# Linear attention with channels-first keys and queries rotated before their product

**Profiler page.** The page is one execution under the profiler, slowest core; times in us unless marked ns, Lnnn a source line. Parts: engine busy times, 40 slices in busy tenths (PEclk is TensorE's granted clock), DMA queues, the critical chain, the costliest instruction groups (busy, mean ns, idle before and its releaser), DMA issues. The chain is left out here.

```text
span 2058.5 us, 46086 instructions
## 1 busy us (share of the span) xinstructions
PE 1714.7 (83%) x14912; PEld 1193.0 (58%) x14912; DVE 1350.0 (66%) x4112; ACT 1229.4 (60%) x2906; POOL 1113.5 (54%) x1932
## 2 busy tenths in 40 slices
PE   4989999978796888779699988799778887879984
PEld 2668888867343444344355555599733444448984
DVE  3468888845673655467677786365578778756554
ACT  2346666654463777746366655678535666567863
POOL 3146656543354556436666658555366665443574
PEclk9989999999797999989799999899858899899998
DMA  6664000000002000000000000145200000013544
GB/s 144 106 178 115 1 1 1 1 1 1 1 1 52 1 2 2 1 1 1 1 2 2 2 3 33 52 132 142 74 9 17 9 9 4 15 41 87 133 115 125
DMA packets 110966, 83.25 MB, mean 40 GB/s; under 512 B 16701, under 2 KB 101806, under 8 KB 110607
## 3 DMA queue, kind: packets, MB, share of 16 engines
q1 hardware_dynamic: 102316, 63.05, 12.6%
q0 software_dynamic: 8416, 17.29, 2.7%
HBM read 51.78 MB, written 31.12 MB: 40 GB/s over the span
## 5 line engine op out<-in xcount | busy, mean ns | idle before, releaser
L2163 ACT ACTIVATE a2prob<-PS 128x512 f32<-128x512 f32 x256 | 143.9, 597 | 96.6 <-PE PS L1892 96.6
L1638 DVE TENSOR_REDUCE a2mx<-PS 128x4 f32<-128x1024 f32 x128 | 155.7, 1218 | 35.7 <-PE PS L1868 34.7
L2163 ACT ACTIVATE a1prob<-PS 128x384 f32<-128x384 f32 x256 | 116.4, 490 | 77.6 <-PE PS L1892 76.6
L1638 DVE TENSOR_REDUCE a1mx<-PS 128x6 f32<-128x768 f32 x128 | 121.9, 953 | 50.2 <-PE PS L1875 48.0
L2166 ACT ACTIVATE a0prob<-PS 128x1024 f32<-128x1024 f32 x128 | 130.0, 1024 | 29.4 <-PE PS L1892 24.2
L1456 POOL TENSOR_SCALAR_AFFINE_SELECT a1prob<-a1prob 128x256 f32<-128x256 f32 x256 | 98.0, 412 | 70.8 <-ACT a1prob L2163 69.8
L2871 PE MATMUL PS<-k_W2e,m1bhid 128*128 x624 | 85.6, 281 | 13.2 <-DVE m1byo L2759 13.1
L83 PE MATMUL PS<-identb,parts 128*128 128x128 bf16 x1024 | 80.7, 227 | 15.5 <-DVE parts L1653 7.9
L2715 POOL DMA_INDIRECT gy<-rows_out,pos x64 | 61.1, 954 | 57.4 <-issue 16.2
L2860 PE MATMUL PS<-m1bxT,m1bw 128*128 128x128 f32 x624 | 87.5, 285 | 4.9 <-ACT m1bxT L2903 3.9
L2860 PE MATMUL PS<-m1axT,m1aw 128*128 128x128 f32 x624 | 85.8, 282 | 4.5 <-ACT m1axT L2903 3.9
(11 more groups left out here) (536 smaller groups left out, 5343.5 us busy)
## 6 DMA issues: line engine op xcount, KB each, us to landing
cv_im<-turned SPq DMA_DIRECT2D x48, 129.0 KB, 4.4
m1awr<-expert_rows SPq DMA_DIRECT2D x77, 66.0 KB
m1bwr<-expert_rows SPq DMA_DIRECT2D x77, 66.0 KB
rows_in<-la_blank SPq DMA_DIRECT2D x78, 64.0 KB, 1.6
rows_out<-m1ayo SPq DMA_DIRECT2D x38, 128.0 KB
m1axin<-rows_in SPq DMA_DIRECT2D x35, 128.0 KB
rows_marked<-in_blank_rows SPq DMA_DIRECT2D x39, 65.0 KB, 2.3
m1bxin<-rows_marked SPq DMA_DIRECT2D x19, 130.0 KB
```

What stands on the lines that cost most here:

```text
L1638: v.tensor_reduce(mx[:, 2 * j:2 * j + 2, :], bank[:, :, 0:SEG * seg_len].rearrange("p h (s n) -> p h s n", n=seg_len), AX.X, ALU.max).then ...
L2163: act.activation(prob[:, h % RING, 0:n_prob], SB[(b * NH + h) % NSB][:, 0:n_prob], ACT.Exp, scale=scale).then_inc(s["exp"], 1)
```

**Timings so far.**

| | before |
|---|---|
| median of three | 2057.56 us (2054.79 to 2059.17) |
| span of the profiled execution | 2058.5 us |
| mean granted TensorE clock, whole span | 0.919 |
| busy share of the span: TensorE, VectorE, ScalarE, GpSimd | 83%, 66%, 60%, 54% |
| gelu of the queries, first and last start of 64 | 119.1 and 425.7 us |
| longest waits from 160 to 420 us: GpSimd for VectorE's mean and variance | 95.5 us in 53 waits |
| ScalarE for the query projection | 60.7 us in 53 waits |
| TensorE's weight load for the masked blocks of VectorE | 17.9 us in 26 waits |

**Computes.**

```python
def rope(x):                       # cos, sin: (256, 128), each frequency twice
    xp = x.reshape(b, n, half, 2)
    xr = jnp.stack([-xp[..., 1], xp[..., 0]], axis=-1).reshape(b, n, c)
    return x * cos + xr * sin

def linear_attention(x, Wq, bq, Wk, bk, Wv, bv, g, bb):
    q = gelu(x @ Wq + bq) + 0.21
    k = gelu(x @ Wk + bk) + 0.21
    v = x @ Wv + bv
    q_r, k_r = rope(q), rope(k)
    # 16 heads of 8 channels
    kmean = jnp.mean(k, axis=2, keepdims=True)
    z = 1.0 / (jnp.einsum('bhnd,bhmd->bhnm', q, kmean) + 1e-06)
    kv = jnp.einsum('bhnd,bhne->bhde', k_r, v) / n
    out = jnp.einsum('bhnd,bhde->bhne', q_r, kv) * z
    return layernorm(out + x, g, bb)
```

**Patch.** Keys are projected channels first into `A[:, 0:N]`; ScalarE's gelu adds their bias and sums them along the tokens by its accumulator output (`ksum`). TensorE transposes the keys back to tokens first into PSUM, and VectorE reads them there for both rotation products. The values alone are projected tokens first, into the second half of `D`, and VectorE adds their bias. VectorE's shuffle swaps neighbouring channels of the queries (`qp`), GpSimd multiplies both by cosine and sine (the sine now carries the sign) and adds them into `qc`; the values are then one product, into the second half of `A`. The product with ones, the turned blocks, their matrix and ScalarE's copy of them go away. The order of operations changes on every engine.

```diff
-                pool.tensor_tensor(qs[:, u, :], q[:, u, :], g["sinF"][:, :], ALU.mult).then_inc(s["qsn"], 1)
-            for i in range(K + 3):          # GpSimd: root(i-3), turn_q(i-1)
+            def sin_q(i):
+                pool.wait_ge(s["qp"], i + 1)
+                pool.tensor_tensor(qs[:, u, :], qp[:, u, :], g["sinF"][:, :], ALU.mult).then_inc(s["qsn"], 1)
+            def join_q(i):
+                pool.wait_ge(s["qc"], i + 1)
+                pool.wait_ge(s["qsn"], i + 1)
+                pool.tensor_tensor(qc[:, u, :], qc[:, u, :], qs[:, u, :], ALU.add).then_inc(s["qr"], 1)
+            for i in range(K + 2):          # root(i-2), cos_q(i), root_shift(i-2), sin_q(i), join_q(i)
...
-                bias = g["bkv"][:, layer(i), :].unsqueeze(1).broadcast_to([P, NT, 2 * C])
-                v.wait_ge(s["pkv"], i + 1)
-                v.tensor_tensor(kv[:, u], A[u].rearrange("p (h c) -> p h c", h=NT), bias, ALU.add).then_inc(s["kv"], 1)
+                bias = g["bv"][:, layer(i), :].unsqueeze(1).broadcast_to([P, NT, C])
+                v.wait_ge(s["pv"], i + 1)
+                v.wait_ge(s["q"], i + 1)
+                v.tensor_tensor(vals[:, u], D[u][:, N:2 * N].rearrange("p (h c) -> p h c", h=NT), bias, ALU.add)\
+                 .then_inc(s["v"], 1)
...
-                v.wait_ge(s["k"], i + 1)
-                v.scalar_tensor_tensor(out=kc[:, u], in0=k[:, u], scalar=GELU_SHIFT, in1=g["cosT"][:, :, :],
+                v.wait_ge(s["kt"], i + 1)
+                v.scalar_tensor_tensor(out=kc[:, u], in0=A[u][:, 0:N].rearrange("p (h c) -> p h c", h=NT),
+                                       scalar=GELU_SHIFT, in1=g["cosT"][:, :, :], op0=ALU.add,
...
+            def swap_q(i):
+                v.wait_ge(s["qs"], i + 1)
+                v.stream_shuffle(qp[:, u, :], q[:, u, :], SWAP).then_inc(s["qp"], 1)
...
-            # VectorE: stats(i-3) aggr(i-3) take_kv(i) inverse(i-2) turn_k(i) blocks(i-1) join_k(i) scaled(i-2)
+            # VectorE: blocks(i-2) sin_k(i-1) swap_q(i-1) inverse(i-2) cos_k(i-1) scaled(i-2) residual(i-2)
+            #          join_k(i-1) stats(i-2) aggr(i-2) take_v(i)
...
-                    last = pe.matmul(A[u][:, t * 2 * C:(t + 1) * 2 * C], lhsT=source(i)[:, t * P:(t + 1) * P],
-                                     rhs=g["Wkv"][:, l, :], start=True, stop=True)
+                pe.matmul(A[u][:, 0:N], lhsT=g["Wkv"][:, l, 0:C], rhs=source(i), start=True, stop=True)\
+                  .then_inc(s["pk"], 1)
...
+                    last = pe.matmul(D[u][:, N + t * C:N + (t + 1) * C], lhsT=source(i)[:, t * P:(t + 1) * P],
+                                     rhs=g["Wkv"][:, l, C:2 * C], start=True, stop=True)
...
-                    pe.matmul(D[u][:, N:N + 1], lhsT=k[:, u, t, :], rhs=ones[:, :], start=(t == 0), stop=(t == NT - 1))
+                    last = turn(nc, A[u][:, t * P:(t + 1) * P], k[:, u, t * P:(t + 1) * P], ident[:, :])
...
-                pe.matmul(A[u][:, C:2 * C], lhsT=g["pair_turn"][:, :], rhs=kvbd[:, u, :], start=True, stop=True)\
-                  .then_inc(s["kv2"], 1)
...
-                    pe.matmul(part, lhsT=qc[:, u, tok], rhs=kvbd[:, u, :], start=True, stop=False)
-                    last = pe.matmul(part, lhsT=qs[:, u, tok], rhs=kv2[:, u, :], start=False, stop=True)
+                    last = pe.matmul(A[u][:, N + t * C:N + (t + 1) * C], lhsT=qc[:, u, t * P:(t + 1) * P],
+                                     rhs=kvbd[:, u, :], start=True, stop=True)
...
-            # TensorE: project(i) sum_k(i-1) keys_values(i-1) values(i-2) turn_back(i-3) turn_blocks(i-1) divisors(i-1)
+            # TensorE: turn_k(i-1) turn_back(i-4) keys_values(i-2) divisors(i-2) project_k(i) values(i-2)
+            #          project_v(i) project_q(i) turn_rows(i-1)
...
-                act.activation(k[:, u], kv[:, u, :, 0:C], ACT.Gelu).then_inc(s["k"], 1)
+                act.activation(k[:, u, :], A[u][:, 0:N], ACT.Gelu, bias=g["bk"][:, layer(i):layer(i) + 1],
+                               accum_out=ksum[:, u, :]).then_inc(s["k"], 1)
...
-            # ScalarE: take_q(i) take_k(i) normed(i-3) mean_k(i-1) take_back(i-3) shift_q(i) take_blocks(i-1)
-            #          take_divisors(i-1)
+            # ScalarE: shift_q(i-1) take_divisors(i-2) take_k(i) mean_k(i) normed(i-3) take_q(i) mask_k(i-1)
+            #          take_back(i-3)
```

More of the change, by code:

```diff
@@ L427, in linear_phase @@
     with ExitStack() as ctx:
-        s = semaphores(nc, ctx, "la", "zero pkv pq kv q k qs ks kcs ksum kmean km kvm kvbd kv2 kv2s den dens z qc qsn out yz y "
+        s = semaphores(nc, ctx, "la", "zero pk pq pv q k v kt ht qs kc ks kcs kmean km kvm kvbd qp den dens z qc qsn qr out yz y "
                                       "stats mv ve nm rstd shift un unt h blank late rows")
@@ L437, in linear_phase @@
         minus = sb("minus", [P, NT])
-        ones = sb("ones", [P, 1])
         h = sb("h", [P, U, N])
         q = sb("q", [P, U, N])
-        kv = sb("kv", [P, U, NT, 2 * C])
-        k = sb("k", [P, U, NT, C])
+        k = sb("k", [P, U, N])
+        ksum = sb("ksum", [P, U, 1])
+        vals = sb("vals", [P, U, NT, C])
         kc = sb("kc", [P, U, NT, C])
@@ L447, in linear_phase @@
         kvbd = sb("kvbd", [P, U, C])
-        kv2 = sb("kv2", [P, U, C])
+        qp = sb("qp", [P, U, N])
         z = sb("z", [P, U, NT * NH])
@@ L509, in root, with root_shift @@
                 pool.tensor_tensor(rstd[:, u, :], ve[:, u, :], half[:, :], ALU.pow).then_inc(s["rstd"], 1)
+            def root_shift(i):
+                u = i % U
                 pool.wait_ge(s["nm"], i + 1)
@@ L517, in turn_q @@
                 pool.tensor_tensor(qc[:, u, :], q[:, u, :], g["cosF"][:, :], ALU.mult).then_inc(s["qc"], 1)
-                pool.tensor_tensor(qs[:, u, :], q[:, u, :], g["sinF"][:, :], ALU.mult).then_inc(s["qsn"], 1)
-            for i in range(K + 3):
[L521 to L524, removed]
+            def sin_q(i):
+                u = i % U
+                pool.wait_ge(s["qp"], i + 1)
+                pool.tensor_tensor(qs[:, u, :], qp[:, u, :], g["sinF"][:, :], ALU.mult).then_inc(s["qsn"], 1)
+            def join_q(i):
+                u = i % U
+                pool.wait_ge(s["qc"], i + 1)
+                pool.wait_ge(s["qsn"], i + 1)
+                pool.tensor_tensor(qc[:, u, :], qc[:, u, :], qs[:, u, :], ALU.add).then_inc(s["qr"], 1)
+            for i in range(K + 2):
+                if 0 <= i - 2 < K:
+                    root(i - 2)
+                if i < K:
+                    cos_q(i)
+                if 0 <= i - 2 < K:
+                    root_shift(i - 2)
+                if i < K:
+                    sin_q(i)
+                if i < K:
+                    join_q(i)
         @block.vector
@@ L552, in inverse, with cos_k, sin_k @@
                 v.reciprocal(z[:, u, :], z[:, u, :]).then_inc(s["z"], 1)
-            def turn_k(i):
+            def cos_k(i):
                 u = i % U
-                v.wait_ge(s["k"], i + 1)
-                v.scalar_tensor_tensor(out=kc[:, u], in0=k[:, u], scalar=GELU_SHIFT, in1=g["cosT"][:, :, :],
[L558 to L561, removed]
+                v.wait_ge(s["kt"], i + 1)
+                v.scalar_tensor_tensor(out=kc[:, u], in0=A[u][:, 0:N].rearrange("p (h c) -> p h c", h=NT),
+                                       scalar=GELU_SHIFT, in1=g["cosT"][:, :, :], op0=ALU.add,
+                                       op1=ALU.mult).then_inc(s["kc"], 1)
+            def sin_k(i):
+                u = i % U
+                v.wait_ge(s["kt"], i + 1)
+                pairs = [t.rearrange("p h (c t) -> p (h c) t", t=2) for t in (ks[:, u], g["sinT"][:, :, :])]
+                v.scalar_tensor_tensor(out=pairs[0], in0=A[u][:, 0:N].rearrange("p (k t) -> p k t", t=2)[:, :, ::-1],
+                                       scalar=GELU_SHIFT, in1=pairs[1], op0=ALU.add, op1=ALU.mult).then_inc(s["ks"], 1)
             def join_k(i):
                 u = i % U
+                v.wait_ge(s["kc"], i + 1)
                 v.wait_ge(s["ks"], i + 1)
@@ L578, in scaled, with residual @@
                 v.tensor_tensor(y[:, u].rearrange("p h (n d) -> p (h n) d", d=HD),
-                                A[u][:, 0:N].rearrange("p (n d) -> p n d", d=HD),
+                                A[u][:, N:2 * N].rearrange("p (n d) -> p n d", d=HD),
                                 spread(z[:, u, :], HD), ALU.mult).then_inc(s["yz"], 1)
+            def residual(i):
+                u = i % U
                 v.wait_ge(s["yz"], i + 1)
+                v.wait_ge(s["ht"], i + 1)
                 yu = y[:, u].rearrange("p h c -> p (h c)")
@@ L583, in scaled @@
                 v.tensor_tensor(yu, D[u][:, 0:N], yu, ALU.add).then_inc(s["y"], 1)
[L585 to L591, removed]
+            for i in range(K + 2):
+                if 0 <= i - 2 < K:
+                    blocks(i - 2)
+                if 0 <= i - 1 < K:
+                    sin_k(i - 1)
+                if 0 <= i - 1 < K:
```

(117 more changed lines are left out.)

22 lines of the change are left out of this document (8 added, 14 removed).

**Outcome.** The kernel now needs 3.9% less time.

The changed kernel takes 1978.98 us (median of four, 1965.56 to 1984.91) against 2056.67 us for the kernel before timed beside it: a ratio of 0.9612 with a 95% interval of 0.9577 to 0.9646.

The account below looks back on a forecast made before the run. It took VectorE and TensorE, nearly full and waiting for each other, to bound the 4.9 us step; VectorE would set about 4.4. Over some 60 steps 0.5 us gives 30 us, less about 2: 2029 us, range 2008 to 2046.

Parts of the forecast that it names:

- VectorE's term of the sum: VectorE's work in a linear attention step: 4.27 us falls to 4.1 to 4.25, setting a step of about 4.4 us.
- TensorE is close to its own limit and the two wait for each other in turn: Linear attention stage before: TensorE busy 73.0 and VectorE 69.5 of 80 us, at full clock, in a 4.9 us step.
- the value bias: VectorE's bias addition: 512 columns (691 ns) become 256 out of PSUM, saving 0.27 us a step.
- the key products: VectorE's cosine and sine products of the keys, read from PSUM: 535 and 678 ns become 425 each, saving 0.36 us.
- the shuffle: New VectorE operation on the queries, estimated at 0.4 to 0.45 us like other passes over 256 columns.
- The join of the keys: VectorE's addition of the key products, 581 ns, both operands in SBUF: may lengthen while GpSimd works more.
- stops being a limit: TensorE loses several products and gains two transposes: an estimated 3.7 us a step, so no longer a limit.
- GpSimd was to work 3.9 to 4.1 us a step: GpSimd gains an addition of 0.9 us; with its small operations its work comes nearly to VectorE's.
- The way to the other side: GpSimd's longer work and VectorE's SBUF operations stretch each other: a 5.0 us step, 2064 us; slower had chance 0.08.
- in-order chain GpSimd to ScalarE to TensorE: Alternative cause of a slower result: this chain delays each project, a 5.0 us step, 2064 us; slower had chance 0.08.

**Why the prediction was wrong.**

The main cause of the gain is the order: it gave a loop of waits, which had set the step, three steps for a turn instead of two. Before, this loop went through engines that each work in program order: projection, VectorE's bias addition and the rest of its row to the mean and variance, GpSimd's root (the power that gives one over the standard deviation), ScalarE's normed rows, TensorE's transposes, ScalarE's writing of the rows, and the projection two steps later. One turn took 9.8 us, 4.9 us a step. The change put the bias addition last in VectorE's row, behind the mean and variance, so that the same way round leads to the projection three steps later, and the step fell from 4.867 to 3.571 us. With the changed operations in the old order the kernel took 2054.67 us, no faster than can be measured against before (2057.55 us beside it); with them in the new order, 1978.98. With one VectorE operation moved within the new order, so that another such loop turned once in every step, it took 2270.71 us.

The order did not make the whole gain by itself. Of the 1.30 us that a step lost, 0.57 was idle time of VectorE (0.64 to 0.07) and 0.75 its busy time (4.26 to 3.51). With the changed operations in the old order it was busy only 3.6 to 3.7 us of a step, but idle 1.1 to 1.2: the cheaper operations waited longer. In that run one wait was also longer than before, since the changed value bias waits for the queries' gelu too, so it does not price order and operations apart. Whether the new order would have gained as much with the old operations wasn't tried. By an estimate it would not, unless the order had also shortened VectorE's operations: with VectorE busy for 4.26 us a step as before, no more than its 0.64 us of idle time was to be had, some 40 us of the 78.

Two steps of the prediction failed: its reading of what held the kernel before, and VectorE's term of the sum, which was to set the new step. Step by step:

- "TensorE is close to its own limit and the two wait for each other in turn": this reading failed. TensorE's 73.0 of 80 us and VectorE's 69.5 were taken for two nearly full engines. But neither engine's work alone set the pace: with three of TensorE's products a step and ScalarE's copy taken away from the kernel before, the time stayed at 2055.65 us, and with VectorE's work cut to 3.6 to 3.7 us a step in the old order it stayed at 2054.67. The two engines, at 87 to 91%, waited in a loop: their idle time recurs at the same places, every second step. The waits of VectorE for the projection (0.49 us), of ScalarE for the shift, GpSimd's product of mean and root (0.55), and of TensorE for the normed rows (0.34) were links of it, and following them back would have led to the same operation two steps earlier.
- VectorE's row was priced at 4.1 to 4.25 us and was to set a step of about 4.4: this term of the sum failed. The row measured 3.51 us busy and the step 3.571, which is why the gain was 78 us and not 28. Its terms: the value bias saved 0.30 us (0.27 forecast), the key products 0.44 (0.36 forecast), and the shuffle cost 0.44 by duration (0.4 to 0.45 forecast). The join of the keys (the addition of their two products) was to grow and fell by 0.12. About half of the miss is none of these: a VectorE operation that is ready starts some 0.08 us before the one ahead of it ends, unless it waits or needs that one's result. The durations of a step (the two halves of the mean and variance taken together) sum to 4.68 us before and 4.26 after, but the busy time to 4.26 and 3.51, so the overlap grew from 0.41 to 0.75 us. With the changed operations in the old order it was about 0.6 us already, so the smaller part of this growth came with the order. The estimate took durations off a busy time as if there were none. And VectorE's row did not set the new step alone: without the shuffle the kernel took 1976.98 us, with the same step of 3.571 us.
- TensorE "stops being a limit" at 3.7 us of work: it came out busy for 3.55 of the 3.58 us of a step, and its way with ScalarE from one key projection to the next is as long as the new step.
- GpSimd was to work 3.9 to 4.1 us a step, by products of 0.82 to 0.91 us. These rows were themselves stretched by VectorE. Undisturbed a product takes 0.73 us, and GpSimd works 3.27 us a step (73.15 us in 22.4 steps).
- The way to the other side that the prediction named, that GpSimd's and VectorE's operations stretch each other more, came out reversed: they met less. Before, operations with both operands in SBUF took turns with GpSimd's products (the join 744 ns in the median, 407 undisturbed). After, the keys come from PSUM and the join falls at the end of a product of GpSimd, 457 ns in the median. With the keys read from SBUF again the changed kernel took 1995.02 us and its step 3.849 us.
- The other half of that, an "in-order chain GpSimd to ScalarE to TensorE" that delays each project, named links that bound the kernel before, and took them for a danger of the new one.

A sentence of the Trainium skill fits the join: "SBUF — State Buffer", section "SBUF: two separate sides", has VectorE and GpSimd share a pair of ports as an exclusive lock, held for a whole instruction and taken by VectorE operations with two SBUF inputs. The traces here agree: with the keys' products of the kernel before moved to PSUM, the join took 0.95 us beside a GpSimd product of 0.72 and ended 0.27 us behind it, while the key products, with one operand in PSUM, kept to 424 and 414 ns. One case differs: beside a GpSimd power of 128x2, 0.71 us long, a sine product with both operands in SBUF took its undisturbed 0.42 us, and the measurement decides.

**What to carry to other kernels.**

Where several engines take skewed steps in program order, look for the loop before adding up engines: follow each recurring wait back through what stands ahead of it in its engine's row, until the same operation comes again n steps earlier, and divide its length by n. An operation that waits for fresh data belongs at the end of a row, behind the work that older steps wait for: the way round then has more steps for a turn, as here three instead of two. When a loop is cut, the next limit is the next loop or the next full row. Here VectorE was busy for 3.51 of 3.58 us, and taking its shuffle away brought nothing.

**What the runs showed of the hardware.**

- In these traces a VectorE operation with both operands in SBUF that started while GpSimd ran one of 128x256 ended 0.27 to 0.28 us after GpSimd's: 0.95 us for the join instead of 0.41. GpSimd's own can be stretched too: a shift beside the cosine product took 0.38 us instead of 0.20. A GpSimd power of 128x2, 0.71 us long, delayed nothing: the sine product beside it took 0.42 us.
- In the kernel before, the two key products took 424 and 414 ns in the median from PSUM, and at least 425 and 417 from SBUF, so on this operation the place of the operand costs nothing by itself.
- VectorE's shuffle of 128x256 float32 took 438 ns, and the next operation started 0.33 us after it; its mask load took 14 ns.
- The sum of the gelu costs ScalarE one instruction more, ACTIVATION_READ_ACCUMULATOR, 193 ns, and the operation that uses the sum started 0.23 us after it began. It stands in the chain that is as long as the new step.
- TensorE's granted clock fell in some stretches in which it was less busy: with the bias addition moved it was busy 52.6 us of 80 from 240 to 320 us at a mean clock of 0.75, and the four matmuls of the key-value product took 1.06 us at the lower level instead of 0.61. With the changed operations in the old order it was busy 63 to 64 us of 80 in two windows, at a clock of 1.00 in one and 0.94 in the other.
